# Both normalisations of a cross-attention and expert kernel written as a two-tensor operation

**Profile.** The page is one execution under the profiler, slowest core; times in us unless marked ns, Lnnn a source line. Parts: engine busy times, 40 slices in busy tenths (PEclk is TensorE's granted clock), DMA queues, the critical chain, the costliest instruction groups (busy, mean ns, idle before and its releaser), DMA issues. The chain is left out here.

```text
span 1041.1 us, 46773 instructions
## 1 busy us (share of the span) xinstructions
PE 973.7 (94%) x13512; PEld 802.2 (77%) x13512; DVE 878.4 (84%) x3979; ACT 835.5 (80%) x2520; POOL 723.2 (69%) x1087
## 2 busy tenths in 40 slices
PE   5989999999999999999999999983599999999995
PEld 4778888888888888888888888872366766766664
DVE  5899999999999999999999999994865565666553
ACT  5888999999999999999999999981477667577561
POOL 6676777777777777777777777762177767677673
PEclk9999999999999999999999999985699999999998
DMA  3999888998889998989889889992222322221212
GB/s 114 166 149 170 167 173 162 173 171 170 167 167 172 172 172 163 173 168 172 169 167 172 168 169 170 173 156 51 51 42 45 60 72 50 60 71 31 62 40 71
DMA packets 457484, 135.15 MB, mean 130 GB/s; under 512 B 434400, under 2 KB 450784, under 8 KB 457440
## 3 DMA queue, kind: packets, MB, share of 16 engines
q1 hardware_dynamic: 456576, 132.44, 66.8%
q10 hardware_dynamic: 864, 2.16, 0.6%
HBM read 16.58 MB, written 4.19 MB: 20 GB/s over the span
## 5 line engine op out<-in xcount | busy, mean ns | idle before, releaser
L446 ACT ACTIVATE probs<-neg,negmax 128x120 f32<-128x120 f32 x1024 | 320.3, 387 | 49.8 <-DVE negmax L475 49.4
L475 DVE CUSTOM_DVE_ANT_0 neg<-bk_s,bias_sb 128x120 f32<-128x120 f32 x1024 | 225.3, 273 | 5.9 <-PE bk_s L607 3.3
L299 POOL CAST parts<-probs 128x480 f16<-128x480 f32 x256 | 151.9, 593 | 96.1 <-ACT probs L446 96.1
L1196 POOL TENSOR_TENSOR hid<-hid_f,hid 128x512 f16<-128x512 f32 x128 | 167.0, 1310 | 65.8 <-ACT hid L1150 65.2
L307 POOL TENSOR_TENSOR parts<-o_sb,parts 128x256 f16<-128x256 f32 x256 | 172.1, 672 | 50.7 <-ACT parts L411 50.3
L607 PE MATMUL bk_s<-qk 64*128 64x120 f32 x2048 | 182.3, 296 | 6.4 <-issue 4.6
L559 DVE TENSOR_TENSOR parts<-probs,parts 128x480 f16<-128x480 f32 x256 | 170.8, 667 | 0.0
L1252 DVE TENSOR_TENSOR hid_f<-bk_u,silu 128x512 f32<-128x512 f32 x128 | 88.4, 690 | 83.7 <-POOL hid L1196 39.8
L607 PEld LDWEIGHTS bk_s<-qk 64*128 64x128 f32 x2048 | 135.7, 187 | 28.5 <-issue 8.6
L403 ACT COPY qk<-bk_a 128x496 f32<-128x496 f32 x256 | 146.6, 573 | 3.0 <-PE bk_a L594 3.0
L650 PE MATMUL bk_o<-v_hi,w_f 120*128 120x65 f16 x1024 | 121.7, 196 | 1.6 <-DMA w_f<-parts 1.6
(11 more groups left out here) (167 smaller groups left out, 3452.7 us busy)
## 6 DMA issues: line engine op xcount, KB each, us to landing
y_all<-y SPq DMA_DIRECT2D x128, 64.0 KB, 2.0
wst<-ffn_w SPq DMA_DIRECT2D x64, 96.0 KB, 2.5
w_f<-parts SPq DMA_TRANSPOSE x260, 3.7
x_sb<-x SPq DMA_DIRECT2D x64, 64.0 KB, 2.3
out<-x_sb SPq DMA_DIRECT2D x16, 256.0 KB, 2.2
ctx_f<-ctx_t SPq DMA_DIRECT2D x64, 60.0 KB, 2.4
w_f<-wqkv_t ACTq DMA_DIRECT2D x3, 512.0 KB, 5.4
wp_sb<-wp_t ACTq DMA_DIRECT2D x1, 512.0 KB, 6.2
```

What stands on the lines that cost most here:

```text
L299: pool.tensor_copy(p_parts[g][:, 0, :, 0:K], probs[g % 2][:, :, :]).then_inc(p_hi_ready, 1)
L446: e = nc.scalar.activation(probs[g % 2][:, i, :], neg[g % 2][:, i, :], ACT.Exp, bias=negmax[g % 2][:, i:i + 1], scale=-1.0)
L475: r = nc.vector.tensor_tensor_reduce(out=neg[g % 2][:, i, :], in0=bk_s[i % 2][:, (i // 2) * K:(i // 2 + 1) * K], in1=bias_sb[:, :], scale= ...
L1196: nc.gpsimd.tensor_tensor(hid[1][par][:, ic, :], hid_f[ic % 2][:, :], hid[0][par][:, ic, :], ALU.subtract).then_inc(hid_lo_ready, 1)
```

**Timings so far.**

| what | value |
| --- | --- |
| median of 3 runs (lowest to highest) | 1042.19 us (1038.77 to 1042.43) |
| the profiled execution: its span | 1041.1 us |
| attention stage, by the page's 40 slices | about the first 700 us |
| TensorE busy over the span | 973.7 us (94%) |
| VectorE busy over the span | 878.4 us (84%) |
| ScalarE busy over the span | 835.5 us (80%) |
| GpSimd busy over the span | 723.2 us (69%) |
| granted TensorE clock, 100 to 690 us | 1.00 |

**Reference program.**

```python
def _layernorm(x, axis=-1, eps=1e-05):
    m = jnp.mean(x, axis=axis, keepdims=True)
    v = jnp.var(x, axis=axis, keepdims=True)
    return (x - m) / jnp.sqrt(v + eps)

x = x + _L0_xattn_ref(_layernorm(x), ctx_1024, ctx_1024, bias, Wq, Wk, Wv, Wp)
x = x + _L0_ffn_ref(_layernorm(x), gate_w, w_gate, w_up, w_down)
```

**Patch.** Both normalisations, `(x - mean) * rstd`, keep the mean as a per-partition scalar, and take the reciprocal deviation as a second tensor that is broadcast along the 128 features. What is read and written, where it stands in VectorE's order, and all waits and semaphores are as before.

```diff
-                    nc.vector.tensor_scalar(xn[:, :], x_sb[:, t + 1, :], mv[:, 0, 0:1], rstd[:, 0:1],
-                                            ALU.subtract, ALU.mult).then_inc(xn_ready, 1)
+                    nc.vector.scalar_tensor_tensor(
+                        out=xn[:, :], in0=x_sb[:, t + 1, :], scalar=mv[:, 0, 0:1],
+                        in1=rstd[:, 0:1].to_broadcast([S, D]), op0=ALU.subtract, op1=ALU.mult).then_inc(xn_ready, 1)
...
-                    nc.vector.tensor_scalar(xn2[:, :], x_sb[:, t - 4, :], mv[:, 1, 0:1], rstd[:, 1:2],
-                                            ALU.subtract, ALU.mult).then_inc(xn2_ready, 1)
+                    nc.vector.scalar_tensor_tensor(
+                        out=xn2[:, :], in0=x_sb[:, t - 4, :], scalar=mv[:, 1, 0:1],
+                        in1=rstd[:, 1:2].to_broadcast([S, D]), op0=ALU.subtract, op1=ALU.mult).then_inc(xn2_ready, 1)
```

**Estimate beforehand.** VectorE was taken to bound the attention stage, with TensorE close behind. Of 0.46 us saved a batch, 0.12 was to reach the end, 8 us over 64 batches: 1042 - 8 = 1034 us, range 1026 to 1041.

**After the run.** The kernel now needs 0.55% more time.

The kernel became slower: 1045.79 us (1043.26 to 1046.77, six runs) against 1039.52 us (1038.77 to 1042.43, six runs of the kernel before on the same chip). The ratio is 1.0055, with a 95% interval of 1.0039 to 1.0071. The difference is 6.3 us, or 0.098 us for each of 64 batches. The profiled execution after has a span of 1044.3 us.

The account below looks back on a forecast made before the run.

Parts of the forecast that it names:

- about 280 ns for both: VectorE, attention stage: both normalisations, 662 and 356 ns before, would take about 280 ns each in the two-tensor form.
- the old form waits for GpSimd: First normalisation on VectorE: the two-scalar form waits until GpSimd's cast is done, 0.67 against 0.59 us.
- the 0.46 forecast: Both normalisations on VectorE: 0.38 plus 0.08, that is 0.46 us less work a batch, 29 us over 64 batches.
- VectorE sets the pace: Attention stage: VectorE bounds the time, busy 149.5 of 150 us, with no idle time before its groups.
- TensorE takes over at about 1034 us: Attention stage: TensorE, close behind VectorE, lets only 0.12 us a batch, 8 us over 64 batches, reach the end.
- The way to a slower kernel: Both normalisations: broadcast form waits for GpSimd too, 662 ns or more each, about 20 us, 1062; slower: chance 0.06.

**Why the prediction was wrong.**

**The cause.** The change made the kernel 6.3 us slower because both normalisations still wait until the GpSimd operation beside them has ended, and from there the two-tensor form needs about 0.06 us more for its 128 elements a partition. On VectorE, which was busy 149.5 of 150 us, the two operations grew by 60 and 37 ns (662 to 722 and 356 to 393), and 0.097 us x 64 batches is 6.2 us. With only 64 of 128 columns in the new form the operations were back at 656 and 354 ns and the kernel at 1040.82 us, a ratio of 0.9997 to the kernel before. With GpSimd's cast cut from 0.58 to 0.28 us, the first normalisation in the new form fell from 722 to 417 ns.

**The step that failed: "about 280 ns for both".** The prediction expected the new form to be free of GpSimd, and took this price from two other two-tensor operations, "with GpSimd working beside it". Measured were 722 and 393 ns. Neither of the two rows could stand for the new form, and the trace of the kernel before showed it. One of the two, the residual addition (279 ns), has an input in PSUM. The other, `ffn_lo` (the subtraction for the low parts of the experts' weights, 342 ns), has both in SBUF, but GpSimd was idle beside it. The timeline of the kernel before, VectorE first and then GpSimd:

```profile
412.43 0.34 DVE L553 SCALAR_TENSOR_TENSOR ffn_lo<-wst,ffn_hi 128x192 f32 x1
...
411.75 0.66 POOL L307 TENSOR_TENSOR parts<-o_sb,parts 128x256 f16<-128x256 f32 x1
413.21 0.58 POOL L299 CAST parts<-probs 128x480 f16<-128x480 f32 x1 [0.81 <-ACT probs L446]
```

GpSimd stops at 412.41, `ffn_lo` runs from 412.43 to 412.77, and GpSimd goes on at 413.21. When another order of the work made the two meet, the same `ffn_lo` took 616 ns. A row of the right kind was in the same trace. VectorE's subtraction for the low parts of the probabilities has both inputs in SBUF, and one of the four in a batch starts inside GpSimd's cast of the normalised tile. In the timeline of the kernel before, VectorE first (one that meets the cast, then one that starts with GpSimd idle) and then GpSimd:

```profile
410.22 0.74 DVE L559 TENSOR_TENSOR parts<-probs,parts 128x480 f16<-128x480 f32 x1
...
412.70 0.65 DVE L559 TENSOR_TENSOR parts<-probs,parts 128x480 f16<-128x480 f32 x1
...
410.16 0.29 POOL L343 CAST xn_hi<-xn 128x128 f16<-128x128 f32 x1
```

The one that meets the cast takes 0.74 us instead of 0.65, and ends 0.51 us behind the cast's end at 410.45, for 480 columns. At the same rate 128 columns end about 0.14 us behind it, which is what both normalisations of the change did. So the mean of 666 ns over all of these operations hid a held one, and the step could have been worked out from it. The Trainium skill, in "SBUF — State Buffer", section "Who interferes with whom", states that a DVE instruction with two SBUF inputs contends with a GpSimd instruction that reads SBUF, because its second input comes through the shared read interface. The runs here agree, and show that a broadcast of one number per partition counts as such an input: with both operations moved one behind the other and that input taken from PSUM they took 325 and 339 ns beside GpSimd's work, and in the same place with the input in SBUF 443 and 754.

**What held in that step.** The reading that the old form waits for GpSimd was right. With its 662 ns it ended 0.08 us behind the cast. Written with output rows of odd length (125 of 128 columns, meant to keep it from passing two elements at a time), it was not held: it took 396 ns and ended 0.18 us before the cast. The error was to think that the new form is free of the hold. It is held too, through its second input, and it passes its elements at half the old form's rate. The Trainium skill, in "VectorE: DVE Perf Modes", section "The perf-mode tier table (the rule you actually need)", has `tensor_scalar` at 2x in float32 from SBUF and `tensor_tensor` at 1x. The runs agree in kind: behind the hold, 64 columns in the new form, `scalar_tensor_tensor`, cost what 128 did in the old.

**The price without a hold was low as well.** Operations with a mean read from a per-partition tile took 325 to 396 ns where nothing held them, not 280. In the last batch, where GpSimd was idle beside it, the second normalisation took 0.34 us in the old form (at 716.74 us) and 0.35 in the new (at 720.48): the two forms differ little when nothing holds them. Even without the hold the saving would have been nearer 0.35 us a batch (662 to 325 ns and 356 to 339, with the second input in PSUM) than the 0.46 forecast.

**VectorE sets the pace: right.** Its growth of 0.097 us a batch came out in full (a batch took 10.608 us before and 10.700 after). An extra operation on it, worth 0.045 us a batch net, made the old kernel slower by a ratio of 1.0019 (1.0007 to 1.0031), which is 0.7 to 3.2 us where 2.9 was due.

**TensorE takes over at about 1034 us: not shown.** Three kernels with less held work ended near this number: 1035.3 us with the second input from PSUM, 1036.2 with the shorter cast, and 1036.15 with the odd rows. In the first and the last most or all of the saving went back into `ffn_lo`, so they do not show where TensorE would stop. With the shorter cast VectorE's saving of 19.5 us gave 9.6, but TensorE was no fuller for it: from 100 to 690 us it was busy for 580.4 us, against 583.6 after the change, and its weight loads waited 16.0 us for the probabilities turned by DMA instead of 6.6. Something stopped the saving near the forecast time, but the trace shows a wait for that DMA and not TensorE's own work, so the nearness of the number is no support for the mechanism.

**The way to a slower kernel** that the prediction named, that the broadcast form waits for GpSimd too, was the one that happened, but its price was too high. It put both operations at 662 ns or more, which is 20 us. Each of them is held only until its own neighbour on GpSimd ends, and the second neighbour ends early; so the cost was 6.3 us.

**What to carry to other kernels.**

Before a price is copied from another row, look at the timeline of GpSimd beside that row, and at which inputs lie in SBUF and which in PSUM; a mean is only a price under the same neighbour. An operation whose end keeps the same distance behind another engine's end is held by it, and what its own form then changes is only the last stretch. What let an operation out of such a hold here was taking away its second read from SBUF (one input from PSUM, or a one-input form without the fast mode), and what cut the hold was a shorter neighbour; check afterwards which operation meets GpSimd in its stead.

**What the runs showed of the hardware.**

- From the end of the GpSimd operation, the held operation ended 0.06 to 0.09 us later in the old form with 128 columns and in the new with 64, 0.13 to 0.16 us later in the new form with 128, 0.20 to 0.22 us for `ffn_lo` with 192 columns, and 0.50 to 0.53 us for the low parts of the probabilities with 480. For the two-tensor operations that is about 0.01 us and 1.04 ns a column. It held from 100 to 690 us whether the hold had lasted 0.2 or 0.6 us, with one exception: when the extra operation on VectorE shortened the hold of the old form's second normalisation to 0.21 us, it ended 0.12 us behind, and its 331 ns are about what it takes with no hold.
- Holding goes both ways. GpSimd's cast of the normalised tile took 289 ns in the kernel before, where it started ahead of VectorE's subtraction for the low parts of the probabilities and that was held. It took 350 ns after the change, and 718 with the second input from PSUM, where it started behind that subtraction.
- A busy GpSimd does not always hold. In the kernel before, the same subtraction started 0.01 or 0.02 us into GpSimd's power on 128x2 (1.21 us by the profile) in 29 batches, and took 0.64 us, no longer than elsewhere.
- Removing a hold shifted it: with the normalisations free, `ffn_lo` went from 342 to 572 and 616 ns without any edit of its own.
